# Last group of a routed feed-forward stage: four down tiles over three PSUM banks, and the head's sums ahead of a residual sum

### Which function is being tuned?

```python
shared = jax.nn.silu(xf @ sw1.T) * (xf @ sw3.T) @ sw2.T
h = jax.nn.silu(_grouped_mm(routed_in, w1, counts)) * _grouped_mm(routed_in, w3, counts)
routed_out = _grouped_mm(h, w2, counts)
out = shared.at[flat_idx].add(routed_out)      # flat_idx holds expert numbers 0 to 7
x = x + out
```

### What does the change do?

In the last group, its own four down tiles go to the banks of gate, up, down and gate, in this order, and each waits for what last read its bank. On VectorE the three sums of end 0 stand before the last residual sum of "down before" instead of behind it. The fold (end 2) stands in the list between down tiles 1 and 2, and no longer between the halves of down tile 2.

```diff
@@ -2012,7 +2012,7 @@
         return z_bank if number(g) == 0 else t_bank[0]
 
     LOOP_FROM = 4
-    END_TURN, END_DOWN, END_FOLD = 23, 25, 28
+    END_TURN, END_DOWN, END_FOLD = 23, 25, 27
 
     def last_order():
 
@@ -2027,6 +2027,10 @@
 
     def is_step(i):
         return 0 <= i < STEPS
+
+    def down_bank(g, t):
+
+        return (g_bank, u_bank, z_bank, g_bank)[t] if number(g) == LAST else z_bank
 
     def load_raw(sp, n, w):
         view = w.rearrange("(t p) c -> p t c", p=P)
@@ -2376,7 +2380,7 @@
         def rows_out(g, t):
             dve.wait_ge(r_loaded[t // 2], g.n * 16 + 16)
             dve.wait_ge(z_done, g.n * TILES + t + 1)
-            V.tensor_tensor(resb[:, t], z_bank[:], resb[:, t], ALU.add).then_inc(out_done, 1)
+            V.tensor_tensor(resb[:, t], down_bank(g, t)[:], resb[:, t], ALU.add).then_inc(out_done, 1)
             if number(g) == 0 and t == 0:
                 dve.wait_ge(out_done, 1)
                 V.tensor_copy(first_out[:], resb[0:EXPERTS, 0]).then_inc(first_ready, 1)
@@ -2496,10 +2500,12 @@
                     elif u == "up" and half == 1:
                         hidden(g, i)
                     elif u == "down before" and half == 1:
+                        if i == TILES - 1:
+                            end(0)
                         rows_out(g.plus(-1), i)
                     elif u == "down" and half == 1:
                         rows_out(g, i)
-                    elif u == "end":
+                    elif u == "end" and i > 0:
                         end(i)
                 return
             for t in range(TILES):
@@ -2621,11 +2627,17 @@
             product(u_bank, lambda a, b, k: (sw[1][:, b, k, f * P:(f + 1) * P], xnT[g.par][:, a, k]), ks, u_done)
 
         def down(g, t, ks):
-            if ks[0] == 0:
+            if ks[0] == 0 and number(g) != LAST:
                 wait_for(pe, out_done, g.n * TILES + t)
+            elif ks[0] == 0 and t == 0:
+                pe.wait_ge(silu_done, groups * KC)
+            elif ks[0] == 0 and t == 1:
+                pe.wait_ge(h_done, groups * KC)
+            elif ks[0] == 0:
+                pe.wait_ge(out_done, LAST * TILES + t - 2)
             if t == 0:
                 pe.wait_ge(h_lo, g.n * KC + ks[-1] + 1)
-            product(z_bank, lambda a, b, k: (hidT[g.par][:, a, k, t * P:(t + 1) * P], sw[2][:, b, k]), ks, z_done)
+            product(down_bank(g, t), lambda a, b, k: (hidT[g.par][:, a, k, t * P:(t + 1) * P], sw[2][:, b, k]), ks, z_done)
 
         def product(bank, operands, ks, done):
             for k in ks:
```

### Where does the old version spend its time?

How to read it: one execution, slowest core, us unless ns; L and a number is a source line. 1 busy time by engine, 2 the same in 40 slices (tenths; PEclk the granted TensorE clock), 3 DMA queues, 4 the chain that set the end, 5 groups by cost and what they waited for, 6 DMA issues and landing times.

```text
span 1953.5 us, 43409 instructions
## 1 busy us (share of the span) xinstructions
PE 1898.3 (97%) x13828; PEld 1460.2 (75%) x13828; DVE 1295.4 (66%) x4001; ACT 1030.9 (53%) x2654; POOL 788.4 (40%) x1446
## 2 busy tenths in 40 slices
PE   6999999999999899999998999999999989999998
PEld 5888888888888644444447888888888867787875
DVE  5777777777776677888875565656656566544475
ACT  5777766676777754554444444545444443222252
POOL 2454545454454855655542231222223133222263
PEclk9999999999999999999999999999999999999999
DMA  6342224222334477755663212122221236221131
GB/s 212 119 141 85 84 95 145 94 84 84 120 128 163 160 164 181 179 144 134 140 143 109 78 59 106 55 87 76 78 85 58 105 109 204 98 86 64 65 130 44
DMA packets 197387, 219.54 MB, mean 112 GB/s; under 512 B 105456, under 2 KB 115696, under 8 KB 197248
## 3 DMA queue, kind: packets, MB, share of 16 engines
q1 hardware_dynamic: 197248, 217.93, 36.1%
HBM read 144.47 MB, written 50.35 MB: 100 GB/s over the span
## 4 chain that ended last, share of the span: by engine, by line
PE 90%; DVE 3%; issue 2%; DMA 2%; POOL 1%; SPq 1%; ACT 1%; POOLq 0%; DVEq 0%; ACTq 0%
PE bank L1124 19%; PE bank L1110 18%; PE bank L2633 13%; PE bank L1834 10%; PE bank L1180 9%; PE bank L1195 6%; PE bank L1849 5%; PE bank L1163 5%; PE bank L1100 2%; DMA b_hqT<-b_hq 1%; PE bank L2539 1%; SPq L1393 1%; PE bank L2672 1%; DVE m_hrow L2470 0%; POOL a_probs L552 0%
## 5 line engine op out<-in xcount | busy, mean ns | idle before, releaser
L552 POOL TENSOR_SCALAR a_probs<-a_probs,a_rinv 128x256 f32<-128x256 f32 x512 | 237.4, 483 | 303.1 <-DVE a_rinv L891 303.1
L677 ACT ACTIVATE a_probs<-a_probs,a_negm 128x256 f32<-128x256 f32 x512 | 254.6, 502 | 113.3 <-DVE a_negm L875 112.6
L552 POOL TENSOR_SCALAR c_probs<-c_probs,c_rinv 128x256 f32<-128x256 f32 x128 | 67.1, 534 | 374.6 <-DVE c_rinv L891 374.6
L875 DVE CUSTOM_DVE_ANT_0 a_probs<-bank,a_mbias 128x256 f32<-128x256 f32 x512 | 191.7, 417 | 5.3 <-PE bank L1163 3.4
L2633 PE MATMUL bank<-m_xnT,m_s 128*128 128x512 f32 x768 | 187.2, 395 | 2.7 <-DVE m_hid L2374 2.7
L884 DVE COPY a_pT<-bank 128x512 f32<-128x512 f32 x128 | 88.2, 689 | 137.9 <-PE bank L1180 137.7
L2633 PEld LDWEIGHTS bank<-m_xnT,m_s 128*128 128x128 f32 x768 | 144.3, 190 | 34.3 <-DVE m_hid L2374 3.3
L677 ACT ACTIVATE c_probs<-c_probs,c_negm 128x256 f32<-128x256 f32 x256 | 127.0, 500 | 75.2 <-DVE c_negm L875 75.2
L1180 PE MATMUL bank<-a_ident,a_probs 128*128 128x128 f32 x1024 | 155.4, 275 | 8.3 <-ACT a_pT L685 4.6
L1180 PEld LDWEIGHTS bank<-a_ident,a_probs 128*128 128x128 f32 x1024 | 122.1, 141 | 26.0 <-issue 8.6
L1652 ACT ACTIVATE b_hq<-b_hround 128x1024 bf16<-128x1024 f32 x64 | 67.3, 1052 | 124.5 <-POOL b_hround L1579 120.7
(11 more groups left out here) (284 smaller groups left out, 4345.2 us busy)
## 6 DMA issues: line engine op xcount, KB each, us to landing
kept<-a_cT SPq DMA_DIRECT2D x32, 512.0 KB, 5.4
m_ew<-in_L_ffn_w_dram SPq DMA_DIRECT2D x24, 512.0 KB, 8.7
a_cbuf<-in_ctx_dram SPq DMA_DIRECT2D x16, 512.0 KB, 6.3
a_xbuf<-in_x_dram SPq DMA_DIRECT2D x16, 512.0 KB, 5.9
a_resb<-in_x_dram SPq DMA_DIRECT2D x16, 512.0 KB, 4.2
x<-a_resb SPq DMA_DIRECT2D x16, 512.0 KB, 2.8
b_xbuf<-x SPq DMA_DIRECT2D x32, 256.0 KB, 2.9
b_resb<-x SPq DMA_DIRECT2D x32, 256.0 KB, 3.3
```

Source lines behind the costliest of these rows:

```text
L552: last = nc.gpsimd.tensor_scalar(pr, pr, rinv[:, s, r:r + 1], 0.0, ALU.mult, ALU.add)
L677: nc.scalar.activation(pr, pr, ACT.Exp, bias=negm[:, s, h % 2, t:t + 1], scale=-1.0, accum_out=ssum[:, s, QT * (h % 2) + t:QT * (h % 2) + ...
L875: nc.vector.tensor_tensor_reduce(out=probs[:, s, h % 2, t], in0=s_bank[h][:, t * SEQ:(t + 1) * SEQ], in1=mbias[:, el.par], scale=-sm_scale ...
```

### What were the times without the change?

| what | value |
|---|---|
| median of 3 runs | 1955.63 us (1953.5 to 1956.96) |
| the profiled execution | 1955.26 us, its span 1953.5 us |
| TensorE busy | 1898.3 us, 97% of the span |
| chain that ended last, TensorE's share | 90% |
| VectorE busy | 1295.4 us, 66% |
| ScalarE busy | 1030.9 us, 53% |
| GpSimd busy | 788.4 us, 40% |
| GpSimd's last lower half of the hidden tile (input of the last group's down tiles) | starts at 1925.80 us, takes 1.29 us |
| last store of the output | issued at 1951.00 us |

### What did the forecast say?

TensorE was taken to set the kernel's end. Stops of 3.8 us plus 1.55 us of clock in tile 0 made 5.35 us off 1955.6, or 1950.3 us, range 1948.3 to 1952.6.

### Faster or slower?

The kernel needs nearly the same time, 0.32% less.

| what | before | after |
|---|---|---|
| median, 9 runs each | 1953.50 us (1950.59 to 1956.96) | 1946.72 us (1944.06 to 1951.49) |
| ratio to before | | 0.9968, 95% interval 0.9955 to 0.9982 |
| span of the profiled execution | 1953.5 us | 1943.4 us |
| TensorE busy | 1898.3 us | 1891.6 us |

The change makes the kernel faster by 0.32%, some 6.2 us by the ratio; the two medians lie 6.8 us apart, and the interval of the ratio stands for 3.5 to 8.8 us. The kernel before, at 1955.63 us in its first three runs, has 1953.50 us over nine. The two profiled spans differ by 10.1 us, but not all of that is the change's: the last group already begins 3.9 us earlier (its count product stands at 1858.16 us, against 1862.07 us before), after stages that are the same in both.

A forecast was written before the change was run, and what follows sets the result against it.

The forecast's parts named there:

- the three stops: TensorE's waits before the head's transposes (2.10 us) and down tiles 2 and 3 (0.85 us each) go whole, together 3.8 us.
- the half clock goes with the long stop: Down tile 0, at 1.2 GHz after the 2.10 us stop, was expected to keep full clock, 1.55 us more.
- The failed step, its larger part: The start of the sum: 5.35 us taken off 1955.6 us, giving 1950.3 us.
- The failed step, its smaller part: The sum for the last group: 3.8 us of stops plus 1.55 us of clock in tile 0, 5.35 us.
- what the banks do: Three banks remove both 0.85 us waits, before down tiles 2 and 3; tile 1 gains nothing from its bank.
- the sums: The head's three VectorE sums, put first, take about 1.3 us and are done near 1926.5, during "down before".
- the slower end: Unbroken work brings 1.2 GHz over tile 0, small products and tile 1: 1959.8 us; chance 0.02 of over 0.2% slower.

### Why was the prediction right on the stops and the clock, and too high in its time?

The main cause: TensorE, which sets the end, no longer stands still in the last group. The trace has 6.17 us less from the end of the fourth down-before tile to the end of the span (25.66 to 19.49 us), and the kernel took 1946.72 us instead of 1953.50 us (0.9968, interval 0.9955 to 0.9982), and when it was timed again 1947.72 us instead of 1953.44 us. Three parts make up the 6.17 us: 3.77 us of stops, 1.58 us of half clock in down tile 0 (the first of the last group's four down tiles), and 0.8 us of slower restarts. The prediction had 5.35 us off 1955.6 us, or 1950.3 us, with a range of 1948.3 to 1952.6 us, and the time lies 3.6 us under the forecast and below the range. The 5.35 us themselves lie inside what was timed (3.5 to 8.8 us by the interval), so it is the traces and not the timings that show what the sum lacked.

- **Right: the three stops.** The prediction said that the stop of 2.1 us before the head's transposes and two of 0.85 us before down tiles 2 and 3 would go whole, 3.8 us on the path that sets the end. All three are gone, 3.77 us. With only the head's sums put back behind the last residual sum of "down before", the stop of 2.10 us was back.
- **Right: the half clock goes with the long stop.** It expected 1.55 us from a down tile 0 at full clock, against 1.58 us measured. When the full change was given a stop of 2.19 us before down tile 3, that tile took 4.54 us, with a granted clock of 0.50 in its last 3 us, and down tile 0 stayed at 1.00. In the last group, all three stops of 2.1 to 2.2 us, in three kernels, were followed by half clock, and none of the stops up to 1.74 us (the longest of these was put before down tile 3 in the same way); each kernel was profiled once, the full change twice. The Trainium skill, page "TensorE: Matmul & The Clock Gate", section "What's actually happening", has the clock gated down when the engine rests and released by activity, at two levels of 1.2 and 2.4 GHz; the trace agrees, with 0.50 in down tile 0 behind the stop and 1.00 in the same tile after the change. The clock did not fall in the stop itself: before, it was 1.00 from 1929.90 to 1930.40 us, as the work began again, and 0.50 from 1931.00 us on.
- **The failed step, its larger part: where the sum started.** The prediction took its 5.35 us off 1955.6 us, the median of three runs, and nine runs of the same kernel have 1953.5 us, 2.1 us less. From there, 5.35 us less is 1948.2 us, and a range as wide as the stated one, from 1946.2 us on, would have held the measured 1946.7 us. The range was too narrow for a start known only by three runs that spread over 3.5 us.
- **The failed step, its smaller part: the sum stopped at the stops' own length.** It left out that work that follows a stop also runs slower at full clock. Before, the two transposes took 0.44 us behind their stop, and 0.22 us after; the fold (the short product that brings the head's sum to eight rows) with down tiles 2 and 3 took 7.25 us and takes 6.63 us. Together 0.84 us, which the sum lacked. With all down tiles in one bank, tile 3 takes 3.03 us behind its stop of 0.85 us, whereas tiles 2 and 3 in a row take 5.68 us, 2.84 us each. With it the sum would have been 6.2 us, and from 1953.5 us that is 1947.3 us. The last 0.6 us to the measured 1946.7 us are within the spread of the runs.
- **Incomplete in its share: what the banks do.** It gave both waits of 0.85 us to the three banks and nothing to the moved fold. With one bank for all, but the fold between tiles 1 and 2, tile 2 had no stop: the fold's 0.95 us covers the wait, and is worth 1.1 us of the stretch there. The banks added 2.0 us to that, from tile 3 and from tile 0, which would otherwise wait some 0.64 us for the residual sum that empties the one bank. The prediction did not see that stop of tile 0, which putting the sums first uncovers. Its total was not touched by this. Whether the banks alone, with the fold at its old place, would also have freed tile 2 was not run.
- **Wrong in size, without effect: the sums.** It put the three sums at 1.3 us. They take 2.2 us, because the third takes 1.31 us instead of 0.42 us, and are ready at 1923.44 us, 0.3 us before TensorE's transposes start.
- **Did not come: the slower end.** The prediction's way to a slower kernel was that unbroken work brings more half clock. The granted clock is 1.00 from the transposes to the last product.

The parts alone: with only the sums ahead the stretch is 3.0 us shorter, with only the banks and the moved fold 2.4 us (23.3 us), and all together 6.2 us. The last 0.8 us come from the wait of tile 0, which goes only when both are there. Timed, each half came to 0.9996 (0.9986 to 1.0005) and 0.9995 (0.9985 to 1.0004), within noise of no change, the first less than its trace shows. The reason is open. The mean granted clock of the timed executions, on record to three digits each, bears on it: it averages 0.9952 over the ten with only the sums ahead, and 0.9952 over the nineteen of the kernel before beside them. Tile 0 at full clock would by itself raise it by some 0.0008 (an estimate, 1.6 us of 1950 us). The full change timed again has 0.9953 against 0.9953. So the 1.6 us of clock are shown by the profiled executions alone; on average over the timed ones the clock did not gain, while the full change still saved its 5.7 us. The spread is visible in the profiles: the stages ahead of the last group have stops of 2.0 us near 1600 us and of 2.7 to 2.9 us near 1625 us, and in the eight profiled executions both were followed by half clock in five and by full clock in three, with the same instructions there.

### What carries over to other kernels?

When a stop of the engine that sets the end is taken away, count more than its length: add what the work behind it lost to a slow restart (0.2 to 0.3 us for each stop here) and to a lower clock (1.6 us behind the stop of 2.1 us in the profiled executions), read from the row that follows it and from a like row that follows no stop. Before giving each wait a buffer of its own, look for work in the same list that can be moved into the wait: the fold, one place earlier, covered one wait with no further bank. And before a sum of a few microseconds is taken off a median of three runs, look at the spread of those runs.

### What did the runs show of the hardware that was not expected?

- The third of the head's sums, with both inputs in SBUF, took 0.42 us before and 1.31 us after. GpSimd's subtraction ran beside it, from 1921.87 us for 1.29 us:

```profile
1921.87 1.29 POOL L2167 TENSOR_TENSOR m_hidT<-m_hid,m_hidT 128x512 fp32r<-128x512 f32 x1 [2.31 <-ACT m_hidT L2248]
```

  The sum ends 0.28 us after it (1923.44 against 1923.16 us), as if it had been held until then. All six profiled executions with the sums ahead show the same, 1.31 to 1.32 us and an end 0.27 to 0.28 us after GpSimd's; in both with the sums behind, GpSimd is at rest and the sum takes 0.42 us. Three such operations with GpSimd at rest took 1.33 us together in the kernel with the stop of 2.19 us before tile 3. The second sum, with one input in PSUM, also ran beside GpSimd's operation and kept its 0.42 us. The Trainium skill, page "SBUF — State Buffer", section "Who interferes with whom", says that a VectorE instruction with two SBUF inputs contends with a GpSimd instruction that reads SBUF, and that the ports they share are an exclusive lock. The lengths agree with that, and no run here moved GpSimd's operation by itself to test it.
- Half clock after a stop is not certain, and the length of the stop alone does not decide it. A stop of 2.0 us near 1600 us was followed by it in five profiled executions and not in three, and in the last group three stops of 2.1 to 2.2 us all were. Near 1570 us it came in the kernel before behind stops of no more than 0.99 us, and in the same place after the change it did not. The windows view of that place, before and then after:

```profile
1570.00:1580.00 10.00, 10.00 (x55) 7.59 (x54) 6.62 (x16) 1.45 (x3) 5.71 (x10) 0.88 0.00 0
1570.00:1580.00 10.00, 9.93 (x60) 7.55 (x60) 7.44 (x18) 2.49 (x5) 5.71 (x10) 1.00 0.00 1
```

  So a stop below 1.74 us is not shown to be safe elsewhere. These are few executions; what decides it was not separated.
- Where a stop of 2.1 to 2.2 us in the last group was followed by half clock, the clock fell roughly 1 us after work had begun again. In the kernel with the stop before tile 3 the tile starts at 1941.76 us, and the granted clock is 1.00 from 1942.30 to 1942.80 us and 0.51 in the next half microsecond.
- In the chain that ended last, a tile of twelve products takes 2.72 to 2.77 us behind products of the same shape or the transposes, 2.94 to 2.96 us behind the 32 small products or the fold, and 3.01 to 3.05 us behind a stop of 0.6 to 0.85 us, all at full clock.
